# Stack loads, stored parts, weight loads, expert front and second attention rearranged in a four-layer sequence kernel

**Trace summary.** The page is one execution under the profiler, slowest core; times in us unless marked ns, Lnnn a source line. Parts: engine busy times, 40 slices in busy tenths (PEclk is TensorE's granted clock), DMA queues, the critical chain, the costliest instruction groups (busy, mean ns, idle before and its releaser), DMA issues. The chain is left out here.

```text
span 1116.1 us, 20000 instructions
## 1 busy us (share of the span) xinstructions
PE 727.9 (65%) x6532; PEld 411.1 (37%) x6532; DVE 624.4 (56%) x1502; ACT 530.7 (48%) x849; POOL 491.0 (44%) x594
## 2 busy tenths in 40 slices
PE   3822578888847899999768499999681112386700
PEld 1411244444423344444233256556370111254500
DVE  2943468677556877777766223233477789321214
ACT  1420456666625666666457477777421006422102
POOL 0871346555542455555336444444208100468831
PEclk8965689999969999999989699999855555599955
DMA  7533322222000000000036899888006200144454
GB/s 156 177 118 90 108 67 69 66 73 71 6 1 1 0 1 1 1 1 1 1 113 213 204 186 181 150 155 155 2 0 193 75 1 1 27 89 91 60 116 124
DMA packets 138476, 87.72 MB, mean 79 GB/s; under 512 B 10722, under 2 KB 134050, under 8 KB 138274
## 3 DMA queue, kind: packets, MB, share of 16 engines
q1 hardware_dynamic: 132770, 82.57, 30.7%
q0 software_dynamic: 5632, 4.20, 2.8%
HBM read 56.99 MB, written 29.36 MB: 77 GB/s over the span
## 5 line engine op out<-in xcount | busy, mean ns | idle before, releaser
L1211 POOL TENSOR_TENSOR m_prod<-m_upc,m_gatec 128x512 f32<-128x512 f32 x64 | 99.6, 1557 | 114.7 <-DVE m_upc L1063 114.7
L2370 ACT ACTIVATE a_prob<-a_ps_pair 128x1024 f32<-128x1024 f32 x96 | 96.5, 1023 | 59.8 <-PE a_ps_pair L2181 56.8
L2411 POOL TENSOR_SCALAR_AFFINE_SELECT a_prob<-a_prob 128x512 f32<-128x512 f32 (+1 forms) x96 | 75.5, 787 | 105.7 <-ACT a_prob L2370 105.1
L2319 DVE TENSOR_REDUCE a_mx<-a_ps_pair 128x4 f32<-128x1024 f32 x64 | 78.0, 1223 | 77.6 <-PE a_ps_pair L2222 77.5
L751 POOL TENSOR_SCALAR_AFFINE_SELECT a_prob<-a_prob 128x512 f32<-128x512 f32 (+1 forms) x96 | 75.5, 787 | 97.3 <-ACT a_prob L713 97.3
L713 ACT ACTIVATE a_prob<-a_ps_b 128x1024 f32<-128x1024 f32 x96 | 98.6, 1029 | 31.2 <-PE a_ps_b L448 29.5
L1798 POOL DMA_INDIRECT m_y<-normed,m_idx x32 | 31.0, 970 | 103.2 <-DVE m_idx L1886 93.7
L1153 ACT ACTIVATE m_gate<-m_ps_g,bgu 128x512 f32<-128x512 f32 x64 | 43.9, 686 | 53.5 <-PE m_ps_g L914 53.4
L937 PE MATMUL m_ps_d<-m_act,wd 128*128 128x512 f32 x128 | 65.6, 594 | 2.3 <-DVE m_act L1073 2.3
L914 PE MATMUL m_ps_g<-m_x1T,wgu 128*128 128x512 f32 x128 | 65.8, 596 | 0.0
L916 PE MATMUL m_ps_u<-m_x1T,wgu 128*128 128x512 f32 x128 | 65.4, 592 | 0.0
(11 more groups left out here) (281 smaller groups left out, 1818.2 us busy)
## 6 DMA issues: line engine op xcount, KB each, us to landing
scratch_q<-p_parts SPq DMA_DIRECT2D x16, 384.0 KB, 2.6
scratch_k<-p_parts SPq DMA_DIRECT2D x16, 384.0 KB, 2.6
qst<-scratch_q SPq DMA_DIRECT2D x32, 192.0 KB, 3.3
kst<-scratch_k SPq DMA_DIRECT2D x32, 192.0 KB, 4.0
w<-in_w SPq DMA_DIRECT2D x8, 578.0 KB
qst<-scratch_q SPq DMA_DIRECT2D x64, 64.0 KB, 3.5
kst<-scratch_k SPq DMA_DIRECT2D x64, 64.0 KB, 4.0
qst<-scratch_q SPq DMA_DIRECT2D x32, 128.0 KB, 3.4
```

The costliest lines, as they stand in the source:

```text
L1211: nc.gpsimd.tensor_tensor(prod[:, n % 2, :], upc[:, n % 2, :], gatec[:, n % 2, :], ALU.mult).then_inc(s_pr, 1)
L2319: nc.vector.reduce_max(mx[:, w % 2, :, 2 * f:2 * f + 2, 1:2], pair[p][:, :].rearrange("p (m h k) -> p m h k", m=2, h=2), AX_X).then_inc(s_ ...
L2370: nc.scalar.activation(prob[:, r % 6, :], pair[(0, 2, 1)[j]][:, :], ACT.Exp, scale=scale, bias=0.0).then_inc(s_e, 1)
L2411: nc.gpsimd.affine_select(out=blk, in_=blk, compare_op=ALU.is_ge, fill=0.0, base=0, pattern=[[0, n], [1, P]], channel_multiplier=-1).then_ ...
```

**Starting point.**

| What | Value |
|---|---|
| time, median of 3 runs (range) | 1115.69 us (1115.14 to 1118.65) |
| the profiled execution's own time | 1117.81 us |
| its span in the trace | 1116.1 us |
| busy PE / DVE / ACT / POOL | 727.9 / 624.4 / 530.7 / 491.0 us |
| mean granted clock of TensorE, share of full | 0.834 |
| first-layer projection, from the start to the last store's issue | 71.5 us |
| first attention, first scores to last residual | 121.7 to 318.9 us |
| PE, DVE, ACT, POOL busy in 196 to 224 us (of 28 us) | 23.59, 20.00, 17.95, 15.37 us |
| second attention, first scores | 635.4 us |
| PE, DVE, ACT, POOL busy in 672 to 700 us (of 28 us) | 25.71, 8.88, 22.13, 13.04 us |

**Computes.**

```python
x = layernorm(x + attn0(x))     # 16 heads of 8, rotary q and k, causal softmax
x = layernorm(x + experts0(x))  # 8 experts, best two of each token, gated
x = layernorm(x + attn1(x))     # 16 heads, 16 features each, causal, weights
                                # 1 + s + s*s/2 with s = q.k / 4, divided by their sum
x = layernorm(x + experts1(x))  # 8 experts, each takes its own 512 tokens

# attn0
q, k = rope(x @ Wq), rope(x @ Wk)
att = softmax(where(causal, q @ k.T * 8 ** -0.5, -inf))
out = (att @ v) @ Wo + bo
# attn1
y = einsum('bhtD,bhtdD->bhtd', taylor(q), cumsum(taylor(k) * v))
y = y / (sum(taylor(q) * cumsum(taylor(k))) + 1e-12)
```

**Change tried.** The first layer's stored parts become four (middle, high, high, low), so that one batch's stacks take 8 loads instead of 12. The loads of the first four batches move into the projection, after its chunks 2 and 3. The order of the projection's other loads changes, the bias is added by batch, and the later weights are loaded two at a time during the first attention. In the expert layer the normalisation is spread over three engines and a cleared tile is narrower. The second attention is a function of its own, unrolled, with one output tile for each unit, v sums accumulated into that tile by TensorE, and the copies on other engines. `attend` is gone.

```diff
+MID_HI_LO = (1, 0, 2)
+NSTORE = 4
+RUNS0 = {"q": ((0, 0, 4), (4, 0, 2)), "k": ((0, 0, 2), (2, 0, 4))}
...
+NLOAD0 = 8
...
-    scratch = [nc.dram_tensor(f"scratch0_{n}", [NCH, NPART, P, CH], BF16, kind="Internal").ap() for n in "qk"]
+    scratch = [nc.dram_tensor(f"scratch0_{n}", [NCH, NSTORE, P, CH], BF16, kind="Internal").ap() for n in "qk"]
...
+def load_stacks(sp, b, stacks, scratch, done):
+
+    s, t0 = 2 * b % BUFS, T * (b % 2)
+    for name, st, sc in (("q", stacks[0], scratch[0]), ("k", stacks[1], scratch[1])):
+        src = sc[b // 2, :, :, :].rearrange("s (d h) t -> (s d) h t", h=H)
+        for m in range(2):
+            for s0, part, n in RUNS0[name]:
+                r0 = 64 * m + HD * s0
+                sp.dma_start(st[r0:r0 + HD * n, s:s + 2, :, :].rearrange("p s i t -> p (s i) t"),
+                             src[HD * part:HD * (part + n), m:H:2, t0:t0 + T]).then_inc(done, 16)
 
...
+                def load(c):
+                    after(sp, s_vp, c - 1)
+                    sp.dma_start(xc[:, c % 2, :], io["xT"][:, c * CH:(c + 1) * CH]).then_inc(s_xc[c % 2], 16)
...
+                def store(c):
                     for j in range(2):
-                        n = 2 * c + j
-                        sp.wait_ge(s_lo, n + 1)
-                        src = parts[:, 2 * u + j, :, :]
-                        dst = scratch[j][bass.ds(c, 1), :, :, :].rearrange("c s p t -> p (c s) t")
-                        sp.dma_start(dst, src).then_inc(s_store[2 * u + j], 16)
-
-                for u in range(2):
-                    load(u, u)
-                for st, src, r0 in ((stacks[0], io["qrows"], 6 * HD), (stacks[1], io["krows"], 6 * HD)):
...
+                sp.dma_start(wqk[:, :, :], io["wqk"]).then_inc(s_w, 16)
+                load(0)
+                sp.dma_start(rot[:, :, 0, :], io["rot"]).then_inc(s_rt, 16)
+                sp.dma_start(wv[:, :], io["wv"]).then_inc(s_w, 16)
+                load(1)
+                for dst, src in ((tri_f[:, :], io["tri"]), (wo[:, :], io["wo"]), (bo[:, 0, :], io["bo"]), (upper[:, :], io["upper"])):
+                    sp.dma_start(dst, src).then_inc(s_more, 16)
+                for c in range(NCH):
+                    if c + 2 < NCH:
+                        load(c + 2)
+                    store(c)
+                    if c == 1:
+                        constant_rows(stacks[0], io["qrows"])
+                    if c == 2:
+                        constant_rows(stacks[1], io["krows"])
+                    if 3 <= c < 7:
+                        part = slice(NTILE // 4 * (c - 3), NTILE // 4 * (c - 2))
+                        sp.dma_start(xn[:, part, :], io["x"].rearrange("(t p) c -> p t c", p=P)[:, part, :]).then_inc(s_xn, 16)
+                    if c in (2, 3):
+                        for i in range(2):
+                            sp.wait_ge(s_store[2 * (c % 2) + i], 32)
+                        for b in (2 * c - 4, 2 * c - 3):
+                            load_stacks(sp, b, stacks, scratch, s_first)
                 for n in range(4):
-                    sp.wait_ge(s_store[n], 16 * (NCH // 2))
-                sp.wait_ge(s_xn, 16)
+                    sp.wait_ge(s_store[n], 32 * (NCH // 2))
+                sp.wait_ge(s_xn, 64)
                 sp.wait_ge(s_rows, 64)
+                sp.wait_ge(s_more, 64)
+                sp.wait_ge(s_first, 16 * NLOAD0 * BUFS // 2)
 
...
-                ve.wait_ge(s_w, 112)
-                for i in range(4):
-                    nc.vector.tensor_copy(tri4[:, i, :], tri_f[:, :]).then_inc(s_tri, 1)
                 nc.vector.tensor_copy(ident_bf[:, :], ident[:, :]).then_inc(s_tri, 1)
+                ve.wait_ge(s_rt, 16)
...
+                ve.wait_ge(s_more, 64)
+                for i in range(4):
+                    nc.vector.tensor_copy(tri4[:, i, :], tri_f[:, :]).then_inc(s_tri, 1)
...
-        by_pool = [c >= 3 for c in range(NCH)]
-
-        def dve_tiles(c):
-            return 3 if by_pool[c] else 4
...
-                    for t in range(4 * c, 4 * c + dve_tiles(c)):
+                    for t in range(4 * c, 4 * c + 2):
...
+                nc.vector.scalar_tensor_tensor(shift[:, :], stats[:, :, 0], -1.0, norm.rstd[:, :], ALU.mult, ALU.mult).then_inc(s_sh, 1)
...
+                def normalise(c):
+                    t = 4 * c + 2
+                    nc.scalar.activation(xn[:, t, :], xn[:, t, :], ACT.Identity, scale=norm.rstd[:, t:t + 1],
+                                         bias=shift[:, t:t + 1]).then_inc(s_x1a, 1)
...
-                nc.gpsimd.memset(wtp[:, :, :], 0.0).then_inc(s_wz, 1)
                 for c in range(NCH):
-                    if by_pool[c]:
-                        t = 4 * c + 3
-                        nc.gpsimd.tensor_scalar(xn[:, t, :], xn[:, t, :], stats[:, t, 0:1], norm.rstd[:, t:t + 1],
-                                                ALU.subtract, ALU.mult).then_inc(s_x1p, 1)
+                    t = 4 * c + 3
+                    nc.gpsimd.tensor_scalar(xn[:, t, :], xn[:, t, :], stats[:, t, 0:1], norm.rstd[:, t:t + 1],
+                                            ALU.subtract, ALU.mult).then_inc(s_x1p, 1)
+                    if c == 3:
+                        nc.gpsimd.memset(wtp[:, :, :], 0.0).then_inc(s_wz, 1)
+                nc.gpsimd.memset(wTp[:, :, :], 0.0).then_inc(s_wTz, 1)
                 nc.gpsimd.tensor_copy(bdp[:, 0, :], bd[:, :]).then_inc(s_bd, 1)
...
-                def load(b):
-
-                    after(sp, s_b, 3 * (2 * b + 2 - BUFS))
-                    s, t0 = 2 * b % BUFS, T * (b % 2)
-                    for name, st, sc in (("q", qst, scratch[0]), ("k", kst, scratch[1])):
-                        src = sc[b // 2, :, :, :].rearrange("s (d h) t -> (s d) h t", h=H)
-                        for m in range(2):
-                            for s0, part, n in SLOT_RUNS[name]:
-                                r0 = 64 * m + HD * s0
-                                sp.dma_start(st[r0:r0 + HD * n, s:s + 2, :, :].rearrange("p s i t -> p (s i) t"),
-                                             src[HD * part:HD * (part + n), m:H:2, t0:t0 + T]).then_inc(s_st[b % (BUFS // 2)], 16)
...
-                for b in range(BUFS // 2):
-                    load(b)
-                for name, dst in consts["later"].items():
-                    sp.dma_start(dst[tuple(slice(None) for _ in dst.shape)], io[name]).then_inc(s_later, 16)
+                later = list(consts["later"].items())
                 for u in range(1 - LEAD, NU):
                     if u + 2 < NU:
                         max_rows(u + 2)
                     if u % 2 == 1 and 0 <= u and u + BUFS < NU:
-                        load((u - 1 + BUFS) // 2)
-                sp.wait_ge(s_later, 16 * len(consts["later"]))
+                        sp.wait_ge(s_b, 3 * u + 3)
+                        load_stacks(sp, (u - 1 + BUFS) // 2, stacks, scratch, s_st[(u - 1) // 2 % (BUFS // 2)])
+                    if u >= 2 and u % 2 == 0:
+                        for name, dst in later[u - 2:u]:
+                            sp.dma_start(dst[tuple(slice(None) for _ in dst.shape)], io[name]).then_inc(s_later, 16)
+                assert NU - 2 >= len(later)
+                sp.wait_ge(s_later, 16 * len(later))
...
+                def add_bias(b):
+                    nc.gpsimd.tensor_tensor(xn[:, 2 * b:2 * b + 2, :], xn[:, 2 * b:2 * b + 2, :],
+                                            bo[:, :, :].to_broadcast([P, 2, C]), ALU.add).then_inc(s_bias, 1)
...
+def attend_taylor(nc, stacks, scratch, v_all, xn, stats, consts, wo):
+
+    depth, bufs = 6 * FD, 4
+    scale = FD ** -0.5
+    ident, upper = consts["ident"], consts["upper"]
...
+                def load(u):
+
+                    after(sp, s_b, 3 * (u - bufs) + 3)
+                    h0, t0 = UH * (u % 2), T * ((u // 2) % 2)
+                    for name, st, sc in (("q", qst, scratch[0]), ("k", kst, scratch[1])):
+                        src = sc[u // 4, :, :, :].rearrange("s (d h) t -> (s d) h t", h=H)[:, h0:h0 + UH, t0:t0 + T]
+                        for s0, part, n in SLOT_RUNS[name]:
+                            sp.dma_start(st[FD * s0:FD * (s0 + n), u % bufs, :, :],
+                                         src[FD * part:FD * (part + n), :, :]).then_inc(s_st[u % bufs], 16)
+
+                for u in range(NU):
+                    load(u)
+
+            @block.tensor
+            def _(pe):
...
+                def prefix(u):
+
+                    par, h0 = (u // 2) % 2, UH * (u % 2)
+                    pe.wait_ge(s_vr, u // 2 + 1)
+                    after(pe, s_ev, u - 1)
+                    rows = [v_row[:, par, t, h0:h0 + UH, :].rearrange("p h d -> p (h d)") for t in range(2)]
+                    nc.tensor.matmul(ps_x[u % 2][:, 0:T], rows[0], seen[:, :], start=True, stop=False, skip_group_check=True)
+                    nc.tensor.matmul(ps_x[u % 2][:, P:T], rows[1], seen[:, 0:P], start=False, stop=False,
```

(132 more changed lines are left out.)

591 lines of the change are left out of this document (157 added, 434 removed).

**After the run.** Run time went down by 5.1%.

The changed kernel takes 1059.85 us (median of 4 runs, 1058.81 to 1061.24) against 1117.17 us: a ratio of 0.9485, 95% interval 0.9457 to 0.9513, so 57.3 us less. The profiled execution's span is 1057.1 us (before 1116.1), its mean granted clock 0.835 (0.834).

The account below looks back on a forecast made before the run. The prediction took the SyncE queue to bound the first attention and TensorE to be nearly full in the second. From 1115.7 us it took 20, 22, 3 and 6 us to reach 1065 us, range 1041 to 1086.

Parts of the forecast that it names:

- first mechanism: First attention: the SyncE queue, not an engine, sets the 12.1 us of two units; twelve stack loads cost 0.72 us each.
- The first attention, 20 us less: With eight loads TensorE and its waits set about 10.7 us a period, over 13 loading periods: 20 us less.
- VectorE's earlier start, 10 us: Before the first scores: VectorE's first work no longer waits until 20.8 us for the late constants, worth about 10 us.
- The gap from the projection's end to the first scores, 32 us less: 48 stack loads and weights no longer hold back the first maxima: about 15 us instead of 47.
- The early loads inside the projection, 20 us more: 32 loads at 0.72 us, 23 us, ahead of the projection's inputs and stores; buffers hide little, 20 us lost.
- a gain of 22 us: Net before the first scores: 10 us and 32 us less, 20 us back for loads in the projection's queue.
- The expert front, 3 us: First expert layer's front loses most of VectorE's 0.7 us normalisations, worth 3 us.
- The second attention, 6 us: TensorE nearly full; longer weighted runs, halved output transposes, growing v sums: 0.2 us a unit, 6 us less.
- The danger that the prediction named: Issue costs by size: first attention stays 12.1 us, projection grows 35, second attention loses; about 1126 us, slower's chance 0.04.

**Why the prediction was right, and where it was not.**

The prediction said 1065 us, 1041 to 1086, and the time was 1059.85. Its first mechanism was right and is the main cause: in the first attention one DMA queue, SyncE's, set the pace, and it pays for each load, not for its bytes. With the stored parts put back to three and 12 loads a batch instead of 8, and all else of the change kept, the kernel took 1097.4 us, 37.6 us more, where the whole change had gained 57.3. Two units of the first attention then took 12.7 us in the mean, instead of 10.1, with TensorE busy 24.6 of 30 us instead of 28.9. Some 7 of the 37.6 us, as an estimate from the periods with and without them, are the issues of the later weights, which the change had moved into that stage and for which the slower queue has no room.

Point by point:

- **The first attention, 20 us less.** It was 27.9 us less. The prediction let TensorE and its waits set 10.7 us for two units, against 12.1; they took 10.1 in the mean, against 12.2, because TensorE came to 28.86 of 30 us busy with hardly a wait. It also counted 13 periods that load, where there are 12. These give about 25 us, and the rest lies at the stage's ends.
- **VectorE's earlier start, 10 us.** It was 9.3: its first product moved from 21.5 to 12.25 us.
- **The gap from the projection's end to the first scores, 32 us less.** It was 34.2, from 50.6 to 16.4 us between the last store's issue and the first scores. With the first loads issued there, and not in the projection, it was still 21.0 us shorter than before: 16 fewer stack loads (35.8 us of issue down to 22.2) and the 8.2 us of weights that no longer stand in front. The early loads gave the other 13.2.
- **The early loads inside the projection, 20 us more.** From VectorE's first product to the last store it was 27.0 us more, 22.5 of it by these loads: with them issued at the attention's start instead, the stretch took 54.3 us, where it had taken 49.7 before the change and took 76.7 after it. The other 4.6 belong to the projection's other changes and were not taken apart. The issue was sized right, 23.8 us for 32 loads against 23 forecast. It acted through late inputs: TensorE waited 22.0 us for three of them, 18.5 of it for the two that were issued behind 16 stack loads each. The three chunks that followed such a wait ran at a granted clock of 0.54 to 0.69, between the two levels of 1.2 and 2.4 GHz, so that their eight matmuls took 5.3 to 6.8 us instead of the 3.60 at full clock. The prediction netted the move as part of a gain of 22 us and did not ask whether the move alone gains. It does not: it cost 22.5 us in the projection and gave 13.2 in the gap. With these loads issued at the attention's start the first scores came at 96.05 us instead of 105.30 and the kernel took 1051.56 us, 8.3 us less.
- **The expert front, 3 us.** With the old layer put back the time was 1060.02 us, so nothing. The prediction read eight normalisations in 5.64 us as 0.7 us each. They were not: two took 3.54 and 3.35 us, up to the end of a clear of 3.51 us on GpSimd, and the others 0.33 to 0.63. The first weighed product came 0.4 to 3.4 us sooner, the less the lower the granted clock was in that front (24.3 us at 0.86, 27.1 at 0.74, and 27.5 to 27.7 at 0.82 with the old front). The 64 products behind it took 1.4 us longer than with the old layer, 198.6 against 197.1 to 197.2 us, at full clock in all traces. The prediction did not look for such a loss, and its cause stays open.
- **The second attention, 6 us.** This was the step that failed most: with the old function put back the kernel took 1078.64 us, so the new one is worth 18.8 us. The prediction priced the longer runs of weighted v, the halved transposes and the v sums at 0.2 us a unit. The whole function was worth about 0.6. The old order of the weighted v in the new function cost 5.9 us. Two more transposes a unit cost 2.2 us, which the intervals do not tell from nothing, and 3.6 us of the stage, because about half of their 6.3 us fits where TensorE waits for the mask. The rest, some 11 us, was not isolated. The trace of before has 10.5 us in which TensorE stood idle until ScalarE had copied the output tile out, and the changed kernel has none of that, as it has two tiles and the copy lies beside the third scores. The prediction looked at such a row (0.30 us of idle until that copy, in front of a weighted group) and read only its 0.64 us of work.

That the sum came so near is in part luck. It had 51 us less, and the traces differ by 59.0. The attentions gained 7.9 and 13.9 us more than forecast. Against that, the start gained 5.5 us less (16.5, not 22), the expert layer was 2.2 us longer in the later trace instead of 3 shorter, and the unchanged stretches were 3.0 us longer.

The danger that the prediction named, that an issue costs by its size, is refuted by the traces: six loads took 4.34 us, 0.72 each, and four loads of the same bytes in all 2.54, 0.64 each.

On such queues the Trainium skill's page "DMA: Bandwidth & Descriptors", section "Issuing engines are not separate DMA queues", says that spreading DMAs over engines saves only the sequencer's time of initiating them, which is usually small relative to the DMA itself. For one load this case's trace agrees: 0.64 us of issue against about 3 us from issue to landing in the changed kernel's first attention. But the issues of one queue add up: in the first attention of the kernel before sixteen of them took nearly all of each period of 12.1 us while the DMA engines were at a share of 0.24, and the many small times were what set the pace.

The inputs that TensorE waited for were late because they were issued late, and this case does not show that loads in front of them slowed their landing. The two that stood behind 16 stack loads each landed 7.1 and 6.1 us after their issue. With those loads moved away, two inputs still took 6.1 and 7.8 us, and in the kernel with three stored parts two inputs issued behind 24 stack loads landed in 3.1 us.

**What to carry to other kernels.**

Where a DMA queue issues without a gap, count its issues and price each (0.64 to 0.72 us for the stack loads here): storing a part twice so that four loads do the work of six was worth 37.6 us when it alone was taken back, more than the rest of the change. Moving issues to an earlier stage is no gain in itself; ask what stands behind them in the same queue, for here inputs and stores did, and the move lost about 8 us. Do not price an instruction by the mean of a group: here two of eight normalisations took over 3.3 us, the others 0.35 to 0.63. In a tightly packed stage read what ends the idle time in front of the group that you mean to change, and not only the group's own time, and remember that removed work is worth its length only if no wait takes its place.

**What the runs showed of the hardware.**

- The issue time of a DMA on the SyncE queue followed the transfer's form and not its bytes: 0.37 us for a store of 384 KB, 0.36 to 0.50 for most half stores of 256 KB, 0.64 for each of four stack loads of 64 and 128 KB, 0.72 for each of six of 32, 64 and 96 KB, and 0.70 to 0.78 for most 6 KB writes of maxima.
- Sixteen matmuls in one run took 1.07 us, two runs of eight 1.28 us. With the short runs TensorE had no idle time at all (30.00 of 30 us busy) and the unit was 0.2 us slower: as the profile models the ends of matmuls, a busy share near full does not say that the work cannot be had in less time.
- The first expert layer, with the same code, took 227.8 us in one trace and 232.0 in another. Its first 18 us were at a granted clock of 0.81 in the former and 0.69 in the latter, its last 14 us at 1.00 and 0.78. The 198.6 us between its first and last weighed product were the same in both.
- VectorE's first two normalisations of that layer took 3.54 and 3.35 us beside a clear of 3.51 us on GpSimd and ended with it, where the same instruction took 0.33 to 0.63 us afterwards. With the clear moved behind four of GpSimd's normalisations and made narrower, VectorE's first two took 0.36 and 0.33 us.
